# Cross-attention in double steps: two score steps, two turns and two value steps in a row

## The edit

The list of 32 steps becomes one of 16 double steps. In each, TensorE issues the scores of the next two steps, a turn, a second turn and the value matmuls of two key blocks. Projections stand in three places: after the scores (EARLY), between the turns (MIDDLE) and after them (LATE). The output projection y moves from the bank pj to the bank xo, which the weighed values also use. ScalarE, VectorE and GpSimd follow: ScalarE copies the weighed values at the start of an even double step, does both exponentials of the first step before the copy of the first turned tile, and those of the second step before the copy of the second; VectorE does three maxima before its first copy and the fourth after it. What is computed doesn't change.

```diff
-        AHEAD = 2
-        FIRST, LAST = -AHEAD - 1, STEPS + 7
-
-        SLOTS = {FIRST: ["k0", "q0", "v0", "v1"], -2: ["v2", "v3"], -1: ["k1"], 0: ["q1"]}
+        DOUBLES = STEPS // 2
+        FIRST, LAST = -2, DOUBLES + 4
+
+        EARLY, MIDDLE, LATE = range(3)
+        SLOTS = {FIRST: (["k0", "q0"], ["v0", "v1"], []), -1: ([], ["v2", "v3"], ["k1"])}
+
+        def slot(p, place, use):
+            SLOTS.setdefault(p, ([], [], []))[place].append(use)
+
+        for u in range(1, UNITS):
+            slot(2 * u - 2, MIDDLE, f"q{u}")
+        for n in range(4, 4 * B):
+            slot(2 * n - 5, EARLY, f"v{n}")
         for u in range(2, UNITS):
-            SLOTS[4 * u - 5] = [f"k{u}"]
-            SLOTS[4 * u - 4] = [f"q{u}"]
-        for n in range(4, 4 * B):
-            SLOTS[4 * n - 14] = [f"v{n}"]
+            slot(2 * u - 3, LATE if SLOTS.get(2 * u - 3) else MIDDLE, f"k{u}")
         for u in range(UNITS):
-            SLOTS[min(4 * u + 9, STEPS + 4)] = [f"y{u}"]
+            slot(2 * u + 4, EARLY, f"y{u}")
         elsewhere = {"q0": "xt0", "v0": "xt1", "v1": "xo", "v3": "xt0", "k1": "xt1"}
-        uses = [use for t in sorted(SLOTS) for use in SLOTS[t] if use not in elsewhere]
-        borrowed = {n: [(use, 1) for use, home in elsewhere.items() if home == n] for n in ("xt0", "xt1", "xo")}
+        elsewhere.update({f"y{u}": "xo" for u in range(UNITS)})
...
-        xo = Bank(ctx, nc, "xo", borrowed["xo"] + [(f"o{u}", 1) for u in range(UNITS)])
+        xo = Bank(ctx, nc, "xo", borrowed["xo"] + xo_uses)
...
+            for p in range(FIRST, LAST):
+                if 0 <= p + 1 < DOUBLES:
+                    scores(2 * p + 2)
+                    scores(2 * p + 3)
+                for use in at(p, EARLY):
                     project(use)
+                if 0 <= p < DOUBLES:
+                    turn(2 * p)
+                for use in at(p, MIDDLE):
+                    project(use)
+                if 0 <= p < DOUBLES:
+                    turn(2 * p + 1)
+                for use in at(p, LATE):
+                    project(use)
+                if 0 <= p - 2 < DOUBLES:
+                    u, half = divmod(p - 2, 2)
+                    weigh(u, 2 * half)
+                    weigh(u, 2 * half + 1)
...
-                    act.wait_ge(pj.filled, pj.full(0, f"y{u - 2}"))
+                    act.wait_ge(xo.filled, xo.full(0, f"y{u - 2}"))
...
+            for p in range(FIRST, LAST):
+                ahead = 0 <= p + 1 < DOUBLES
+                now = 0 <= p < DOUBLES
+                if p >= 4 and p % 2 == 0 and (p - 4) // 2 < UNITS:
+                    output((p - 4) // 2)
+                if ahead:
+                    exps(2 * p + 2, 0)
+                    exps(2 * p + 2, 1)
+                for use in at(p, EARLY):
+                    keep(use)
+                if now:
+                    turned(2 * p)
+                if ahead:
+                    exps(2 * p + 3, 0)
+                    exps(2 * p + 3, 1)
+                for use in at(p, MIDDLE):
+                    keep(use)
+                if now:
+                    turned(2 * p + 1)
+                for use in at(p, LATE):
                     keep(use)
...
+                now = 0 <= p < DOUBLES
                 if ahead:
-                    maxima(t + AHEAD)
-                for b in last_add(t - 1):
+                    maxima(2 * p + 2, 0)
+                    maxima(2 * p + 2, 1)
+                    maxima(2 * p + 3, 0)
+                for b in last_add(p - 1):
                     normalise(b)
-                if 0 <= t < STEPS:
-                    turned(t)
+                for use in at(p, EARLY):
+                    keep(use)
+                if now:
+                    turned(2 * p)
                 if ahead:
-                    inverse(t + AHEAD, 0)
-                for use in SLOTS.get(t, ()):
+                    maxima(2 * p + 3, 1)
+                    inverse(2 * p + 2, 0)
+                    inverse(2 * p + 2, 1)
+                    inverse(2 * p + 3, 0)
+                for use in at(p, MIDDLE):
                     keep(use)
+                if now:
+                    turned(2 * p + 1)
                 if ahead:
-                    inverse(t + AHEAD, 1)
-                for b in last_add(t):
+                    inverse(2 * p + 3, 1)
+                for use in at(p, LATE):
+                    keep(use)
+                for b in last_add(p):
                     moments(b)
```

More of the change, by code:

```diff
@@ L493, in layer0_cross_attention @@
         UNITS, STEPS = B * PAIRS, 4 * B * PAIRS
-        AHEAD = 2
-        FIRST, LAST = -AHEAD - 1, STEPS + 7
-        SLOTS = {FIRST: ["k0", "q0", "v0", "v1"], -2: ["v2", "v3"], -1: ["k1"], 0: ["q1"]}
+        DOUBLES = STEPS // 2
[8 more added lines that the diff above has]
+            slot(2 * n - 5, EARLY, f"v{n}")
         for u in range(2, UNITS):
-            SLOTS[4 * u - 5] = [f"k{u}"]
-            SLOTS[4 * u - 4] = [f"q{u}"]
-        for n in range(4, 4 * B):
-            SLOTS[4 * n - 14] = [f"v{n}"]
+            slot(2 * u - 3, LATE if SLOTS.get(2 * u - 3) else MIDDLE, f"k{u}")
         for u in range(UNITS):
-            SLOTS[min(4 * u + 9, STEPS + 4)] = [f"y{u}"]
+            slot(2 * u + 4, EARLY, f"y{u}")
         elsewhere = {"q0": "xt0", "v0": "xt1", "v1": "xo", "v3": "xt0", "k1": "xt1"}
-        uses = [use for t in sorted(SLOTS) for use in SLOTS[t] if use not in elsewhere]
-        borrowed = {n: [(use, 1) for use, home in elsewhere.items() if home == n] for n in ("xt0", "xt1", "xo")}
+        elsewhere.update({f"y{u}": "xo" for u in range(UNITS)})
+        uses = [use for p in sorted(SLOTS) for place in SLOTS[p] for use in place if use not in elsewhere]
+        borrowed = {n: [(use, 1) for use, home in elsewhere.items() if home == n and use[0] != "y"] for n in ("xt0", "xt1", "xo")}
         BY_VECTOR = {"k", "y"}
@@ L513, in layer0_cross_attention @@
                 BY_VECTOR.add(f"v{n}")
+        xo_uses = [(f"{kind}{u}", 1) for u in range(UNITS) for kind in "oy"]
         xs = [[Bank(ctx, nc, f"xs{i}{e}", [(f"s{t}", 1) for t in range(i, STEPS, 2)]) for e in range(2)] for i in range(2)]
         xt = [Bank(ctx, nc, f"xt{e}", borrowed[f"xt{e}"] + [(f"t{t}", 1) for t in range(STEPS)]) for e in range(2)]
-        xo = Bank(ctx, nc, "xo", borrowed["xo"] + [(f"o{u}", 1) for u in range(UNITS)])
+        xo = Bank(ctx, nc, "xo", borrowed["xo"] + xo_uses)
         pj = Bank(ctx, nc, "pj", [(u, 1) for u in uses])
@@ L520, in layer0_cross_attention @@
         home = {"xt0": xt[0], "xt1": xt[1], "xo": xo}
-        proj_bank = {use: home[elsewhere[use]] if use in elsewhere else pj for t in SLOTS for use in SLOTS[t]}
+        proj_bank = {use: home[elsewhere[use]] if use in elsewhere else pj for p in SLOTS for place in SLOTS[p] for use in place}
         x_max, x_inv, x_norm = ([sem(f"cross_{n}{e}") for e in range(2)] for n in ("max_ready", "inverse_ready", "normalised"))
@@ L531, in own, with at, last_add @@
             return slice(e * DX, (e + 1) * DX)
-        def last_add(t):
-            return [u // PAIRS for u in range(PAIRS - 1, UNITS, PAIRS) if f"y{u}" in SLOTS.get(t, ())]
+        def at(p, place):
+            return SLOTS.get(p, ([], [], []))[place]
+        def last_add(p):
+            return [u // PAIRS for u in range(PAIRS - 1, UNITS, PAIRS) if f"y{u}" in at(p, EARLY)]
         @block.sync
@@ L604, in _ @@
             pe.wait_ge(cross_in, 5 * 16)
-            for t in range(FIRST, LAST):
-                if 0 <= t + AHEAD < STEPS:
-                    scores(t + AHEAD)
-                if 0 <= t < STEPS:
-                    turn(t)
-                if t >= 4 and (t - 4) // 4 < UNITS:
-                    weigh((t - 4) // 4, (t - 4) % 4)
-                for use in SLOTS.get(t, ()):
-                    project(use)
+            for p in range(FIRST, LAST):
[3 more added lines that the diff above has]
+                for use in at(p, EARLY):
+                    project(use)
+                if 0 <= p < DOUBLES:
[10 more added lines that the diff above has]
+                    weigh(u, 2 * half + 1)
         @block.scalar
@@ L621, in turned, with exps @@
                     .then_inc(xt[0].drained, 1)
[L623 to L628, removed]
+            def exps(t, e):
+                bank = xs[t % 2][e]
+                act.wait_ge(x_max[e], t + 1)
+                act.activation(px[:, t % 4, e, :], bank.t[:], ACT.Exp, bias=xmax[:, t % 4, e:e + 1],
+                               accum_out=xsum[:, t % 4, e:e + 1]).then_inc(bank.drained, 1)
             def keep(use):
@@ L660, in _, with maxima @@
                 dve.engine_nop().then_inc(bank.drained, START)
[L662 to L666, removed]
+            def maxima(t, e):
+                bank = xs[t % 2][e]
+                dve.wait_ge(bank.filled, bank.full(0, f"s{t}"))
+                dve.tensor_reduce(xmax[:, t % 4, e:e + 1], bank.t[:], X, ALU.max, negate=True).then_inc(x_max[e], 1)
```

(37 more changed lines are left out.)

## What the kernel has to compute

```python
xs = jnp.swapaxes(x, 1, 2)            # (512, 128) per sample
cs = jnp.swapaxes(context, 1, 2)
q = xs @ W_q
k, v = jnp.split(cs @ W_kv, 2, axis=-1)
# NUM_HEADS = 8, DIM_HEAD = 64; q, k, v to (b, h, n, d)
attn = jnp.einsum('bhqd,bhkd->bhqk', q * scale, k)
attn = jax.nn.softmax(attn, axis=-1)  # 512 x 512 per head
out = jnp.einsum('bhqk,bhkd->bhqd', attn, v)
out = out.transpose(0, 2, 1, 3).reshape(b, n, INNER)
out = out @ W_out + b_out
return jnp.swapaxes(out, 1, 2)
```

## Baseline

| | |
|---|---|
| median of 3 runs | 524.54 us (523.93 to 541.66) |
| profiled execution | 523.07 us, its span 521.2 us |
| cross-attention in that span | about 137 to 268 us |
| TensorE in 200 to 210 us | busy 10.00 us, granted clock 1.00 |
| VectorE, ScalarE, GpSimd there | busy 6.44, 5.21, 3.43 us |
| starts of three score groups | 207.99, 212.13, 215.23 us |

### One profiled run, no edit

The page is one execution under the profiler, slowest core; times in us unless marked ns, Lnnn a source line. Parts: engine busy times, 40 slices in busy tenths (PEclk is TensorE's granted clock), DMA queues, the critical chain, the costliest instruction groups (busy, mean ns, idle before and its releaser), DMA issues. The chain is left out here.

```text
span 521.2 us, 5842 instructions; the slowest of 8 cores (510.3 to 521.2 us)
## 1 busy us (share of the span) xinstructions
PE 406.2 (78%) x2048; PEld 227.4 (44%) x2048; DVE 271.9 (52%) x553; ACT 183.9 (35%) x468; POOL 116.1 (22%) x187
## 2 busy tenths in 40 slices
PE   4787989898799999999966899896398993002654
PEld 3565757574244434433424244343296861001221
DVE  0144232333486656676622555654717227998774
ACT  2323222221275555565504554413106600301430
POOL 1102111111153333333310313232700006341001
PEclk9798889899899999999985699989599858555757
DMA  8991000000797000000009944000900000000001
GB/s 209 319 307 66 1 0 1 0 0 1 182 323 243 1 1 0 1 0 2 0 1 296 285 167 162 1 0 5 354 6 2 1 0 0 0 0 1 0 1 40
DMA packets 6572, 38.83 MB, mean 75 GB/s; under 512 B 1616, under 2 KB 1872, under 8 KB 3664
## 3 DMA queue, kind: packets, MB, share of 16 engines
q1 hardware_dynamic: 6544, 38.46, 23.3%
HBM read 37.94 MB, written 0.52 MB: 74 GB/s over the span
## 5 line engine op out<-in xcount | busy, mean ns | idle before, releaser
L737 POOL TENSOR_SCALAR px<-px,xinv 128x512 f32<-128x512 f32 x64 | 43.8, 692 | 79.9 <-DVE xinv L671 79.9
L666 DVE TENSOR_REDUCE xmax<-xs 128x1 f32<-128x512 f32 x64 | 41.2, 685 | 16.1 <-PE xs L577 16.0
L627 ACT ACTIVATE px<-xs,xmax 128x512 f32<-128x512 f32 x64 | 43.2, 685 | 3.3 <-DVE xmax L666 3.1
L585 PEld LDWEIGHTS xt<-identf,px 128*128 128x128 f32 x256 | 27.5, 141 | 24.1 <-issue 21.1
L577 PE MATMUL xs<-kx,qx 64*128 64x512 f32 x128 | 36.1, 641 | 0.0
L585 PE MATMUL xt<-identf,px 128*128 128x128 f32 x256 | 34.9, 279 | 0.0
L600 PE MATMUL xo<-pT,vx 128*64 128x512 f32 x128 | 34.1, 616 | 0.8 <-ACT oT L645 0.8
L620 ACT ACTIVATE pT<-xt 128x512 f32<-128x512 f32 x32 | 19.1, 597 | 42.7 <-PE xt L585 42.5
L457 POOL TENSOR_SCALAR pa<-pa,ainv 128x128 f32<-128x128 f32 x32 | 11.3, 372 | 91.4 <-DVE ainv L434 91.4
L271 PE MATMUL y<-wo,oaT 128*128 128x512 f32 x64 | 30.7, 624 | 0.8 <-DVE oaT L438 0.8
L361 ACT ACTIVATE pa<-pa,amax 128x128 f32<-128x128 f32 x32 | 12.4, 390 | 48.4 <-DVE amax L430 48.4
(11 more groups left out here) (294 smaller groups left out, 836.6 us busy)
## 6 DMA issues: line engine op xcount, KB each, us to landing
d<-dram_d_in SPq DMA_DIRECT2D x2, 4096.0 KB, 23.7
w_rows<-dram_w_in SPq DMA_DIRECT2D x8, 1024.0 KB, 9.4
wo<-dram_wo_in SPq DMA_DIRECT2D x1, 4096.0 KB, 31.4
wk<-dram_wk_in SPq DMA_DIRECT2D x2, 1024.0 KB, 12.6
wv<-dram_wv_in SPq DMA_DIRECT2D x2, 1024.0 KB, 16.1
wq<-dram_wq_in SPq DMA_DIRECT2D x1, 1536.0 KB, 11.4
early_square<-dram_agg_in SPq DMA_DIRECT2D x1, 1024.0 KB, 7.7
gate<-dram_gate_in SPq DMA_DIRECT2D x1, 1024.0 KB, 17.0
```

What stands on the lines that cost most here:

```text
L585: mm = pe.transpose(xt[e].t[:, m * 128:(m + 1) * 128], px[:, t % 4, e, m * 128:(m + 1) * 128], ident[:])
L627: act.activation(px[:, t % 4, e, :], bank.t[:], ACT.Exp, bias=xmax[:, t % 4, e:e + 1], accum_out=xsum[:, t % 4, e:e + 1]).then_inc(bank.dr ...
L666: dve.tensor_reduce(xmax[:, t % 4, e:e + 1], bank.t[:], X, ALU.max, negate=True).then_inc(x_max[e], 1)
L737: pool.tensor_scalar(px[:, n, e, :], px[:, n, e, :], xinv[:, n, e:e + 1], 1.0, ALU.mult, ALU.mult)\
```

## Measured

The kernel now needs 0.73% less time.

| | before | after |
|---|---|---|
| times, us | 523.93, 524.54 | 519.69, 519.89, 520.08 |
| ratio, 95% interval | | 0.9927 (0.9906 to 0.9947) |
| profiled execution and its span, us | 523.07, 521.2 | 519.89, 518.0 |
| first scores to last y, us (timeline, all eight cores) | 127.81 to 127.82 | 124.43 to 124.47 |
| changes of the array tile's shape in between | 115 | 49 |

The ratio is 0.73% in favour of the change, about 3.8 us of 524.2 us; the middle of the times listed fell from 524.24 to 519.89 us, 4.3 us, which lies within the interval. The stage itself is 3.4 us shorter, the same on every core to 0.04 us.

What follows compares the result with a forecast made beforehand. TensorE was taken to bound the cross-attention; savings from fewer changes between kinds of matmul, less new waits and a longer end, summed to 3 us saved, passing straight into the end: 521.5 us, range 517 to 527.

Steps and rivals of the forecast that it cites:

- a cost for changing from one kind of matmul to the next: TensorE in cross-attention: four value instructions take 1.08 us, eight in a row 1.94 us, so the second four cost 0.86 us.
- the waits that the new order makes: Second turns wait for ScalarE to empty the first turn's bank; turns side by side wait about 0.45 us for VectorE's copy.
- What the five double steps with y and q save: Five double steps holding output projection y and projection q were to give back 0.55 us each.
- What the start and the double steps with one projection between the turns save: Double steps at the stage's start and those with one projection between turns were to give 1.9 us in all.
- That TensorE bounds the stage: Cross-attention: TensorE busy all the time between 150 and 260 us at granted clock 1.00; the work stays the same.
- terms for values (0.15 us) and scores (0.2 us): Per double step, pairing equal groups was to save about 0.15 us at the values and 0.2 us at the scores.
- The one for the projection between two turns: Per double step, 0.1 to 0.2 us saved where the projection stands between turns, part of 0.5 us in all.
- The wait of the second turn for ScalarE's copy of the first: Bank free not before about 3.85 us after scores start; TensorE there at 2.9 us without a projection, 3.85 us with one.
- The double step without any projection: The one double step with no projection between its turns was to lose 0.55 us.
- Those with v and k: Four double steps with projections v and k, whose turns touch, were to give back 0.1 us each.
- The end: Last two turns touch (0.25 us); last values wait for copy, projection and addition, 1.2 us more than the 0.79 us before.
- The strongest way to the other side: ScalarE or VectorE fall behind, every double step waits 0.5 to 0.8 us more: 531 us; slower by over 2%: chance 0.03.

## Afterwards

### Why the prediction came near in its sum, and which of its terms failed

The main cause of the gain is that TensorE, which is busy without a gap in this stage up to its last values, changes the shape of its array tile less often: 49 times in place of 115. The number that shows it is a run of the old kernel in which only the projection was moved from behind the values to beside the turns, which have its shape: 19 changes fewer, the scores and values of the steps still one group at a time, the same 1.49 us of idle time, and the stage 3.72 us shorter, from 127.81 to 124.09 us, 0.196 us for each change. The whole change shortened the stage by 3.4 us, to 124.45 us. In the rows the weights of a group with the same shape load while the group ahead still runs (204.40 us, with the matmuls of that group running to 204.67 us), and those of a group with another shape only with its own first matmul (202.67 us for y behind the scores). The Trainium skill, "TensorEngine Tiling (Array Packing)", Key Properties, says that "Changing tiling mode (not just tile) drains the TensorE". The trace agrees in so far as every change costs time, 0.15 to 0.196 us; what happens in the array meanwhile no row shows. The Trainium skill, "TensorE: Matmul & The Clock Gate", Single matmul latency, gives one isolated bf16 matmul 398 cycles beyond its columns, which makes an estimate of 0.17 us at 2.4 GHz for what a group can't overlap after a change. The float32 groups here lie near it, and no run shows that it is the same time.

The prediction had the mechanism, a cost for changing from one kind of matmul to the next that is paid less often, and the waits that the new order makes. The step that failed is the size of two terms of its sum. What the five double steps with y and q save was put at 2.75 us and measured 4.2 us. What the start and the double steps with one projection between the turns save was put at 1.9 us and measured 0.4 us (what is left of the 3.4 us when the other terms are taken as measured). The errors, 1.45 us too little and 1.5 us too much, nearly cancel, and that the forecast of 3 us came so near is luck in that part.

Point by point:

- That TensorE bounds the stage and that nothing in the amount of work changes was right: 102.00 us busy of 102.00 us between 150 and 252 us before, and the stage's gain is that of the kernel within its interval (3.4 us against 2.8 to 4.9 us).
- The forecast was 521.5 us, 3 us less than before. Measured were 519.69 to 520.08 us, 3.8 us less by the ratio.
- The double step that gains most was mis-sized. It was forecast to save 0.55 us, and it saved 0.84 us (7.45 against 8.29 us). Its terms for values (0.15 us) and scores (0.2 us) were right, and measured 0.15 and 0.20 us. The one for the projection between two turns was too small, 0.1 to 0.2 us against about 0.5 us: projection and turn have the same shape, so y, turn, q and turn form one run of four groups with no change within it. The forecast gave no working for its 0.1 to 0.2 us.
- The wait of the second turn for ScalarE's copy of the first was placed well: forecast at 3.85 us behind the start of the scores (its own terms, 1.16, 0.65, twice 0.66 and 0.60 us, give 3.73 us), measured at 3.97 us. The double step without any projection was forecast to lose 0.55 us and lost 0.65 us (6.83 against 6.18 us for two bare steps). Those with v and k were forecast to give 0.1 us each and gave 0.11 to 0.21 us; their second turn came 0.51 to 0.70 us late, where the forecast had about 0.45 us for VectorE's copy, and the idle time is put to ScalarE's. With the projections between the turns moved behind them, at as many changes of shape, the stage grew from 124.45 to 131.06 us, slower than the old kernel.
- The start and the double steps with one projection between the turns were over-valued. The first double step took 5.70 us and two steps of before 5.02 us (144.23 to 149.25), a loss of 0.7 us where a gain was forecast. It includes a wait of 0.67 us, up to the scores at 149.63 us, for ScalarE's copy of q, which in the new order stands behind all four exponentials, while no values yet lie in between. In the four with one projection the second turn was ready at 3.72 us and waited for the copy, to start at 3.96 us. The forecast had TensorE get there only as the copy ends, and so saw no wait. Two of them, with values, gave 0.4 us each (6.83 and 6.82 against 7.24 us).
- The end was close: 1.45 us forecast as lost, 1.24 us measured (11.66 us from the second last turn to the last y, 10.42 us before). With y put back into its old bank the wait of 0.88 us for the addition went away and the end got 1.09 us shorter, but each double step with y and q grew by 0.18 to 0.24 us, and the stage stayed the same within 0.1 us (124.37 us).
- The strongest way to the other side, ScalarE and VectorE falling behind in every double step, came true only in parts: of the 16 double steps 7 show a wait for ScalarE's copies and 4 hide one of 0.25 us; the five with y and q have none.

So the gain is a difference of two larger things. The second turns wait 5.6 us, measured between the starts of the groups, and the waits for the copy of q and for the addition add 0.7 and 0.9 us. With the 3.4 us gained, the 66 changes saved were worth about 10.6 us, an estimate of 0.16 us each. Splitting the values around the second turn, which adds 28 changes and takes those 5.6 us away, made the stage 1.4 us shorter still (123.05 us). Other orders were not tried.

### What to carry to other kernels

Where TensorE is never idle and runs matmuls of different tile shapes in turn, try first to order them by shape: moving the projections beside the turns gave here as much as rebuilding the whole schedule (3.7 and 3.4 us). When groups are put in a row, ask what each needs from the one ahead: two that share an output bank wait for the copy of the first, and a group of other work between them, of the same shape, fills that wait at no cost. Measure waits between the starts of groups and not by the idle column alone, which held 3.4 of 5.6 us here. Judge such a change by the length of its stage on every core, which repeated here to 0.04 us, when the times of the whole differ by more than the gain.

### What the runs showed of the hardware

- A change of tile shape on TensorE costs 0.15 to 0.2 us at granted clock 1.00 (2.4 GHz): four value instructions are followed at 1.01 us, eight at 1.87 us; 19 changes fewer gave 3.72 us; two changes more in a double step without waits took 0.30 us.
- Transposes (128\*128) and full projections (128\*128) count as one shape: they follow each other at 0.86 to 0.87 us, with the weights loaded ahead. A wait for a bank goes with the loss of this: where q had to wait for the addition that empties its bank, turn, q and turn followed at 0.95 and 0.96 us without any idle time in the row of the matmul. What held the weight load back there no run isolates.
- A wait costs more than the idle time in the row. Where the idle column had 0.34 us before a turn, the turn started 0.51 us late, and where it had nothing, behind a projection of 1.02 us, 0.25 us late (1.11 us for 0.87 us). An account by the idle column alone (3.4 us gone, 28 changes added, 1.4 us gained) would put a change at 0.07 us; by the starts of the groups it is 0.15 us.
